# One more tile of a cross-network layer computed as a high and a low part, its difference on VectorE

### What does this kernel compute?

```python
e = jnp.stack([tbl_0[ids[:, 0]], ...], axis=1)          # (1024, 39, 16)
z0 = jnp.einsum('bid,bjd->bdij', x0, x0).reshape(B, D, F0 * F0)
cur0 = relu(jnp.einsum('bdk,kl->bld', z0, W0))          # (1024, 128, 16)
next_h, direct0 = jnp.split(cur0, 2, axis=1)
z1 = jnp.einsum('bid,bjd->bdij', x0, next_h).reshape(B, D, F0 * 64)
cur1 = relu(jnp.einsum('bdk,kl->bld', z1, W1))
z = jnp.sum(jnp.concatenate([direct0, cur1], axis=1), axis=-1)
h = jnp.concatenate([z, dense_ctx], axis=1)
h = relu(h @ W_top1 + b_top1)
h = relu(h @ W_top2 + b_top2)
y = h @ W_top3
```

### What was edited?

In the fourth group of each unit VectorE makes three differences instead of two; GpSimd still makes one. So that group has four split tiles and one plain tile, where it had three and two. By the constants that follow from it, `zs`, `z_lo` and the rounding of `z_hi` on ScalarE are three tiles wide in that group, `zr` two tiles wide instead of three, `zs` takes three banks of PSUM instead of two, and the split weights hold 16 tiles instead of 15.

```diff
 GI, SI = 8, 5
 GJ, TJ = 16, 4
-DVE_LO = (2, 2, 2, 2)
+DVE_LO = (2, 2, 2, 3)
 POOL_LO = (2, 2, 2, 1)
 SPLIT = tuple(a + b for a, b in zip(DVE_LO, POOL_LO))
 PLAIN = tuple(SI - n for n in SPLIT)
```

### Where does the old version spend its time?

One profiled execution on the slowest core, in us unless ns is written; L12 is line 12 of the kernel. 1 busy time (PEld: TensorE's weight loads), 2 busy tenths in 40 slices (PEclk: granted clock), 3 DMA queues, 4 the chain that ended last, 5 costly groups with the idle time before them and its releaser, 6 DMA issues.

```text
span 773.4 us, 7945 instructions
## 1 busy us (share of the span) xinstructions
PE 731.3 (95%) x2542; PEld 456.6 (59%) x2542; DVE 675.1 (87%) x515; ACT 399.6 (52%) x570; POOL 576.2 (75%) x452
## 2 busy tenths in 40 slices
PE   0796899999999999999999999999999999999997
PEld 0343466566666666566666666566666666666755
DVE  1226799999999999999999999999999999999794
ACT  1014445656545655656555556556545566555563
POOL 6776678888778887888778887888778877544342
PEclk9999999999999999999999999999999999999999
DMA  4578799989878777788778787888877877875500
GB/s 124 135 182 192 175 215 205 216 207 214 193 168 192 183 186 182 185 214 213 175 165 195 186 193 171 206 212 193 176 176 191 193 182 180 212 203 123 130 1 1
DMA packets 101838, 136.21 MB, mean 176 GB/s; under 512 B 73147, under 2 KB 79726, under 8 KB 89860
## 3 DMA queue, kind: packets, MB, share of 16 engines
q1 hardware_dynamic: 91252, 131.75, 70.2%
q0 software_dynamic: 10240, 2.64, 3.7%
q10 hardware_dynamic: 304, 1.31, 0.7%
HBM read 127.46 MB, written 8.20 MB: 175 GB/s over the span
## 4 chain that ended last, share of the span: by engine, by line
PE 82%; POOL 6%; DMA 4%; DVE 3%; issue 3%; ACT 1%; SPq 0%; DVEq 0%; POOLq 0%
PE cur L545 16%; PE cur L554 13%; PE cur L555 13%; PE cur L525 13%; PE cur L528 10%; PE cur L561 7%; PE cur L535 6%; POOL emb L184 6%; DMA near<-x_dram 3%; PE mlp_ps L582 2%; DVE zr L468 2%; PE mlp_ps L590 1%; DVE zs L463 0%; DVE z L455 0%; DVE z_lo L476 0%
## 5 line engine op out<-in xcount | busy, mean ns | idle before, releaser
L184 POOL DMA_INDIRECT emb<-table,ids_sb x320 | 305.1, 953 | 84.5 <-issue 68.8
L193 POOL TENSOR_TENSOR z_plo<-zr,z_hi 128x1024 fp32r<-128x1024 f32 (+1 forms) x128 | 270.9, 2117 | 101.7 <-ACT z_hi L328 64.0
L323 ACT ACTIVATE z_hi<-zs 128x1024 fp32r<-128x1024 f32 x128 | 131.6, 1028 | 227.8 <-DVE zs L463 227.8
L554 PE MATMUL cur<-z_hi,w_hi 128*128 128x512 f32 x480 | 241.0, 502 | 0.0
L468 DVE TENSOR_TENSOR zr<-feat_rep,factor 128x1536 f32<-128x1536 f32 x128 | 223.3, 1745 | 0.0
L555 PE MATMUL cur<-z_hi,w_lo 128*128 128x512 f32 x480 | 190.0, 396 | 0.0
L476 DVE TENSOR_TENSOR z_lo<-zs,z_hi 128x1024 fp32r<-128x1024 f32 x128 | 155.3, 1213 | 11.3 <-PE cur L561 11.3
L463 DVE TENSOR_TENSOR zs<-feat_rep,factor 128x1024 f32<-128x1024 f32 x128 | 156.3, 1221 | 9.6 <-ACT factor L348 6.0
L545 PE MATMUL cur<-zr,w_sb 128*128 128x512 f32 x320 | 159.5, 596 | 4.4 <-DVE zr L468 4.1
L328 ACT ACTIVATE z_hi<-zr 128x1024 fp32r<-128x1024 f32 (+1 forms) x128 | 121.5, 949 | 40.1 <-DVE zr L468 35.7
L525 PE MATMUL cur<-z,w_sb 117*128 117x512 f32 x256 | 117.7, 603 | 7.5 <-DVE z L449 7.5
(11 more groups left out here) (51 smaller groups left out, 348.3 us busy)
## 6 DMA issues: line engine op xcount, KB each, us to landing
feat_rep<-x_dram SPq DMA_DIRECT2D x32, 1280.0 KB, 8.5
hid_rep<-h_dram SPq DMA_DIRECT2D x31, 1024.0 KB, 12.8
near<-x_dram SPq DMA_DIRECT2D x32, 936.0 KB
own<-x_dram SPq DMA_DIRECT2D x32, 234.0 KB
hop<-x_dram SPq DMA_DIRECT2D x32, 234.0 KB
emb<-table,ids_sb POOLq DMA_INDIRECT x320
h_dram<-act SPq DMA_DIRECT2D x30, 128.0 KB, 4.2
x_dram<-emb SPq DMA_DIRECT2D x32, 80.0 KB
```

The source lines that it names most:

```text
L184: nc.gpsimd.indirect_dma_start(emb[q][:, g, :], None, table, bass.IndirectOffsetOnAxis(ids_sb[:, k:k + 1], 0)).then_inc(gathered[q], 16)
L193: nc.gpsimd.tensor_tensor(z_plo[k % PLO_BUFS][:, 0:POOL_LO[t], :], zr[n % ZR_BUFS][:, 0:POOL_LO[t], :], z_hi[n % HI_BUFS][:, DVE_LO[t]:SPL ...
L323: nc.scalar.activation(z_hi[n % HI_BUFS][:, 0:DVE_LO[t], :], zs[:, 0:DVE_LO[t], :], ACT.Copy).then_inc(hi_made, 1)
L554: nc.tensor.matmul(cur1[:], w1_hi[:, S_AT[t] + s, :], z_hi[n % HI_BUFS][:, s, :], start=False, stop=False)
```

### How fast was the old version?

| | |
|---|---|
| time, median of 3 | 774.3 us (771.87 to 775.38) |
| profiled execution: its own time | 775.23 us |
| its span | 773.4 us |
| TensorE (PE) busy | 731.3 us, 95% |
| VectorE (DVE) busy | 675.1 us, 87% |
| ScalarE (ACT) busy | 399.6 us, 52% |
| GpSimd (POOL) busy | 576.2 us, 75% |
| granted TensorE clock | 0.996 |
| chain of work that ended last | PE 82%, POOL 6%, DMA 4%, DVE 3%, issue 3%, ACT 1% |

### What was predicted before the run?

The prediction took TensorE to set the pace in the steady part, VectorE in the last two units. It summed 774.3 - 4.9 (TensorE's tiles) + 2.4 (late far products) + 1 (last units) = 772.8 us, range 768.5 to 778.5.

### Faster or slower?

About level: a run takes 0.27% less time than it did.

The kernel after takes 771.56 us, the median of 20 runs (770.45 to 775.92), against 774.36 us for the kernel before, the median of 20 (771.6 to 776.4). The ratio is 0.9973 with a 95% interval of 0.9961 to 0.9986: 2.8 us less, or 0.3%. It is a small gain, clear of noise (1.1 to 3.0 us by the interval) and inside the predicted range.

The account below looks back on a forecast made before the run.

Parts of the forecast that it names:

- "no change": Outcome for the whole kernel's time, given chance 0.55, against 0.25 for faster and 0.20 for slower.
- The two losses in its sum: VectorE's far products late for TensorE, 2.4 us; wider products, rounding and difference in the last two units, about 1 us.
- The cause of the gain: On TensorE, a plain tile of about 0.85 us becomes a split tile of about 0.70 us, saving about 0.15 us.
- Its size: TensorE's saving of about 0.15 us in each of 32 units, all on the path: 4.9 us.
- the loss in the steady part: Far products late for TensorE in units without tower matmuls: 8 units times 0.3 us, 2.4 us.
- VectorE had nearly no room left: The wider fourth-group difference adds 0.53 us a unit, 17 us in all, against 22.8 us idle, less 4.9 us.
- the rival forecast of 778 us: VectorE's waits come at fixed places, so half of the 17 us goes through; chance of slower 0.20.
- The loss of 1 us in the last units: In the last two units VectorE sets the pace; wider products, rounding and difference stand in sequence: about 1 us more.

### Why was the prediction right, and where its steps were not?

The forecast was 772.8 us, within 768.5 to 778.5 us, with "no change" as the likeliest outcome; the kernel went from 774.36 to 771.56 us. The direction and the cause of the gain were right. The two losses in its sum were not, and the time came out near in part by luck.

- **The cause of the gain was right.** TensorE sets the pace, and a tile as three f32r matmuls (high by high, high by low, low by high part; 3 x 0.233 us) takes it 0.155 us less than as two f32 passes (2 x 0.427 us). Three of four units became 0.15 us shorter. With VectorE's and ScalarE's new work in place but the tile left as two passes, the stretch from unit 8 to unit 31 took 503.19 us, against 503.24 us in the kernel before and 500.67 us in the kernel after. So the 2.57 us that this stretch gained come from TensorE's tile. With 0.2 us in the last units that makes 2.8 us, as much as the medians differ (1.1 to 3.0 us by the interval). The Trainium skill, page "FP8 and Floating Point Precision", section "TensorE Precision Notes", puts true FP32 at four passes through the array. The trace records two passes for a plain tile, but in time it agrees roughly: 0.854 us against 0.233 us for one f32r matmul is 3.7 to 1, and so three f32r matmuls are still cheaper than one f32 product.
- **Its size shows in fewer units.** The prediction took 0.15 us times 32, 4.9 us. In the first 200 us VectorE waits 36.7 us for the transfer of its operand `near` in the kernel before, and the unit starts are uneven: the first eight lie 15.9 to 24.7 us apart. The start of unit 8 lies anywhere from 201.65 to 204.57 us in six kernels whose first units do nearly the same work. A gain of 0.15 us a unit can't be told there; between the two profiled executions it is 1.03 us. The steady units hold 23 distances, 3.5 us.
- **The step that failed is the loss in the steady part.** The prediction took 2.4 us for VectorE's far products (the last three tiles of the first layer) being late for TensorE in the units of 20.94 us, which have no tower matmuls at their end. Those units gained their 0.15 us in full. The loss is in the unit behind each, it is smaller, and it is another engine's. These units went from 22.63 to 22.66 us instead of to 22.47 us; that is 0.19 us in each of five, about 0.9 us from unit 8 to unit 31. With VectorE's third difference left out they still took 22.64 us. With one of GpSimd's gathers (indirect DMAs that fetch embeddings) moved behind its last difference they took 22.46 us, although TensorE waited for VectorE's far products as before (0.44 us in the row). In the kernel after itself the sixth such unit, which runs when GpSimd has no gathers left, took 22.46 us too, with the same 0.44 us in the row. What held them is GpSimd's row of gathers and differences: it starts 2.34 us after the unit's first matmul and its last difference is done 18.1 us later, before and after alike, and TensorE needs that difference as its last matmul of the unit. Before the change both ended all but together: moving the gather there gained 0.02 us. A TensorE that is 0.15 us faster in such a unit gains nothing, and its wait in the row is 0.19 us longer.
- **VectorE had nearly no room left: right, and cheap here.** Its idle time took in the 0.53 us a unit. It was larger than the 22.8 us that the prediction counted in two groups: with the waits ahead of the other products it was 30.6 us from 100 to 740 us, and 14.3 us were left. So the rival forecast of 778 us, by which half of the 17 us goes through because the waits lie at fixed places, did not come: with VectorE's and ScalarE's work of after and TensorE's of before, the steady stretch was no longer than before. A unit of VectorE takes 21.49 us without waits and a unit of TensorE 21.80 us on average (the four distances make 87.2 us), so 0.3 us was left. With one more difference on VectorE, in the third group, and one less on GpSimd, VectorE took 22.50 us a unit, more than TensorE's 21.80 us, and the kernel took 792.35 us, 2.4% over the kernel before.
- **The loss of 1 us in the last units did not come.** They run at VectorE's pace, but only until `zr`, the products that stay in SBUF: TensorE needs VectorE's low difference `z_lo` after its matmuls on the rounded parts. In the kernel after, the last unit's difference waits 0.40 us for the rounding and is done at 759.16 us, and TensorE takes it at 761.25 us:

```profile
757.40 1.76 DVE L476 TENSOR_TENSOR z_lo<-zs,z_hi 128x1536 fp32r<-128x1536 f32 x1 [0.40 <-ACT z_hi L323]
```

```profile
757.06 1.13 PE L545 MATMUL cur<-zr,w_sb 128*128 128x512 f32 x2 [0.18 <-DVE zr L468]
...
761.25 0.86 PE L561 MATMUL cur<-z_lo,w_hi 128*128 128x512 f32 x3
761.96 0.40 PE L535 MATMUL cur<-z_plo,w_hi 128*128 128x512 f32 x1
```

  The first of these is VectorE's timeline of the kernel after, the second TensorE's. From the start of the fourth group's `zs` to the last matmul it is 761.96 - 754.12 = 7.84 us, and 765.78 - 757.79 = 7.99 us in the kernel before: the gain comes through even there.

The sum landed 1.2 us off because its terms mostly cancelled. Of the expected gain of 4.9 us, 3.5 us belong to the steady stretch, and 0.9 us of that went to the wait for GpSimd; the last units gave 0.2 us; the first units' share stays open. The losses of 2.4 and 1 us for VectorE did not come.

### What carries over to other kernels?

When an engine that sets the pace gets faster by a little, look in each kind of unit for a second engine whose row already ends within that little of it; here the unit with no slack hung on gathers and differences of GpSimd that the change does not touch, and one gather moved behind the difference gave the gain back. Idle time of a helping engine is not the same room everywhere in its order: the same wider difference made VectorE's unit 0.53 us longer in the group where a reduction covers ScalarE's rounding, and 1.01 us longer in the group where nothing does. No run has it in that second group alone, so what the place costs by itself is read from VectorE's rows and not from a time. Comparing unit starts in two timelines resolves a few hundredths of a microsecond a unit, where whole executions of one kernel scatter by 5 us and more.

### What was not expected of the hardware?

An idle time before a weight load is not all lost time for TensorE. A row with 0.19 us of idle time behind GpSimd's difference cost about 0.02 us of the unit, and one with 0.38 us cost 0.20 us. In the first case a matmul was still running: the weight load waits until 442.75 us, and by TensorE's matmul row the two low matmuls ahead of it run until 442.99 us.

```profile
442.37 0.62 PE L561 MATMUL cur<-z_lo,w_hi 128*128 128x512 f32 x2
442.83 0.42 PE L535 MATMUL cur<-z_plo,w_hi 128*128 128x512 f32 x1
```
